# A graph and attention kernel: its input loaded from two queues, its statistics in three batches, and the next stage's first loads issued early

## The chip, the core and the metric

The kernel runs on one core of a Trainium2 chip. Its engines are TensorE (PE, with its weight loads as PEld), VectorE (DVE), ScalarE (ACT), GpSimd (POOL) and SyncE (SP); SP, ACT and POOL also issue DMAs. The metric is the device time of one execution in microseconds, lower being better, as the median of repeated runs.

## The reference

x has 1250 rows of 1024. `src` and `dst` are the ends of 40,000 edges, sorted by `dst`.

```python
xn = _layernorm(x)                                  # (x - mean) / sqrt(var + 1e-5)
# graph part: RMS norm, W_down to 256, attention over the edges, W_up
h  = xn * rsqrt(mean(xn**2) + 1e-6) * rms_w
h  = h @ W_down
xl, xr = h @ Wl, h @ Wr
e  = einsum("ehd,hd->eh", leaky(xl[src] + xr[dst]), att)   # plus a self loop per node
out_gnn = segment_softmax_sum(e, xl[src], dst) @ W_up
# mixing part: linear attention with phi(t) = elu(t) + 1 over 16 heads, W_q, W_k, W_v, W_o
x = x + out_gnn + mix(xn)
# feed-forward part in simulated 4-bit floats
x = x + ffn(_layernorm(x))
```

## The kernel before

The program is five stages, each a block that ends with a barrier of all engines: `prepare`, `score`, `maxima`, `aggregate` and `finish`. Inside a block every engine works through its own list of instructions in order, and the lists meet at semaphores. There is no scheduler: the order is the order of the code.

`prepare` cuts x into ten chunks of 125 rows (x0 to x9 below). SP loads seven of them into `x_rows` (`XB` = 7 slots) and reloads slots for the last three once their transposes are done (L322). For a chunk, DVE takes the moments (`bn_stats`, L596, and `bn_aggr`, L599), ACT the square root (`roots`, L485), DVE the inverse root with one Newton step (`inv_root`, L587 to L591) and the normalised rows (`normalise`, L612). PE transposes them into PSUM (`transposes`, L423), ACT copies the result to `x_hi` (`copy_xt`, L491), and DVE subtracts to get the remainder `x_lo` (`low_part`, L620). PE then multiplies by W_down in three products of high and low parts (`down`, L439 to L441), which need `wd_hi` (ACT, L496) and `wd_lo` (DVE, L683). Two more small products (`xd_transposes`, `left_right`) and DVE's `tables` (L629 to L636) give the rows `xl_rows` that SP stores to DRAM (L332).

The moments and roots go in two batches of five chunks: `statistics(0)` before anything is normalised, `statistics(1)` after `low_part(3)`.

Beside this, the edges are looked at. SP loads `dst_i` and `next_i` ahead of x. DVE checks that `dst` is sorted (L533 to L539, "edge check" below), takes nine counts (L542) and branches over a slow path that sorts. Later it turns the counts into bounds and a table of tiles (L657 to L676, the "bounds block"), POOL gathers the edge lists (L388), and DVE makes the lists of pairs (`pair_lists`).

`score` runs over 81 groups of 512 edges. POOL gathers four rows of `xl_rows` per partition for each group (L872), ACT makes a mask from `local_bc` (`mask`, L967 and L969), PE multiplies it with the targets' rows (L895), DVE and ACT reduce the sum to scores. Between the groups PE works through the mixing part's projections (L912 to L914), whose weights ACT and DVE split into high and low parts (L980, L1065). SP issues the loads: `local_bc` for two groups at a time in two buffers, `w_raw` for one panel at a time in two buffers, and the stores of the gathered rows (`keep`, L819). SP's list for group g is `local(g / 2)` for even g, then `keep(g)`, which waits for that group's gather, then weights.

Of the kernel before, what the change touches and what calls it, by code (L numbers as in the profile page):

```python
# [5 lines left out]
ALU = mybir.AluOpType  # L6
# [28 lines left out]
SLOTS = 5  # L35
PERJ = 10
# [34 lines left out]
def allocate(nc, ctx):  # L71
# [19 lines left out]
    k.s_rows = ctx.enter_context(nc.semaphore("s_rows"))  # L91
    k.s_gath = [ctx.enter_context(nc.semaphore(f"s_gath{i}")) for i in range(SLOTS)]
# [56 lines left out]

def prepare(nc, a, k):  # L150
# [5 lines left out]
    with ExitStack() as ctx:  # L156
# [9 lines left out]
        XB, HB = 7, 5  # L166
        xl_keep = S("xl_keep", [C, NC, XW])
        x_rows = S("x_rows", [C, XB, D])
# [126 lines left out]
        with nc.Block() as block:  # L295
            @block.sync
            def _(sp):
# [6 lines left out]
                for c in range(XB):  # L304
                    sp.dma_start(x_rows[:, c, :], a["x"][C * c:C * c + C, :]).then_inc(s_x[c], 16)
                    if c == HB - 1:
                        for i, name in enumerate(("L0_gnn_rms_w", "L0_mix_bq", "L0_mix_bk", "L0_mix_bv")):
                            sp.dma_start(columns[KC * i:KC * (i + 1), :], a[name].rearrange("(k p) -> k p", p=P)).then_inc(s_col_in, 16)
                        sp.dma_start(att06[:, :], a["L0_gnn_att"].rearrange("(a h) d -> a (h d)", a=1).to_broadcast([P, HID])).then_inc(s_w, 16)
# [23 lines left out]
                sp.wait_ge(s_crow, 48)  # L333
# [64 lines left out]
            def _(pe):  # L398
# [14 lines left out]
                pe.wait_ge(s_col_in, 64)  # L413
                pe.transpose(ps_lr[:, 0:4 * KC], columns[:, :], ident[0:4 * KC, 0:4 * KC]).then_inc(s_col, 1)
                pe.wait_ge(s_cnt, 1)
                pe.matmul(ps_c[:, 0:NC - 1], ones[0:C, :], counts[:, :], start=True, stop=True).then_inc(s_cntp, 1)
# [58 lines left out]
            def _(act):  # L475
                act.dma_start(wd[:, :, :], a["L0_gnn_W_down"].rearrange("(k p) n -> p k n", p=P)).then_inc(s_w, 16)
# [3 lines left out]
                def roots(half):  # L480

                    cs = slice(half * HB, half * HB + HB)
                    for i in range(2):
                        act.wait_ge(s_sq, 2 * half + i + 1)
                        act.activation(sm[:, 2 * i + 1, cs], sm[:, 2 * i, cs], ACT.Sqrt).then_inc(s_root, 1)  # L485

                roots(0)
                def copy_xt(c):
# [5 lines left out]
                    if c == 0:  # L494
                        act.wait_ge(s_wd, KC)
                        act.activation(wd_hi[:, :, :], wd[:, :, :], ACT.Copy).then_inc(s_wdh, 1)  # L496

                def copy_xd(c):
                    act.wait_ge(s_down, c + 1)
                    if c % HB == 0:  # L500
                        act.wait_ge(s_rn, c // HB + 1)
# [20 lines left out]
                for i in range(NC + 4):  # L522
                    if i == HB - 1:
                        roots(1)
# [5 lines left out]
            def _(v):  # L530
                q = Steps(v, s_ov)
                v.wait_ge(s_dsti, 64)
                q.mark(v.tensor_copy(o.dst_f[:, :], o.dst_i[:, :]))  # L533
                q.do(v.tensor_copy(scratch[:, :], o.next_i[:, :]))
                q.do(v.tensor_tensor(scratch[:, :], scratch[:, :], o.dst_f[:, :], ALU.is_lt))
                v.tensor_reduce(o.bad[:, :], scratch[:, :], AX.X, ALU.add).then_inc(s_bad, 1)
                v.wait_ge(s_sum, 1)
# [1435 lines left out]
```

## Time and profile before

| | |
|---|---|
| median of three runs | 1209.0 us (1208.52 to 1209.14) |
| the profiled execution | 1209.75 us, span 1208.0 us |
| end of preparation (the barrier) | 119.9 us |
| score stage | 119.9 to 592 us |
| busy over the whole span | PE 82%, DVE 75%, ACT 49%, POOL 32% |
| busy from 0 to 40 us | PE 3.6 us, DVE 17.2 us of 40 |

Shares of busy time are means over stages. In the first 40 us no engine is full and what counts is what each instruction waited for: in the timelines below the bracket at a row's end is the idle time of the engine just before it, and what ended that. A DMA's row on SP or ACT ("SPq", "ACTq") is its issue, not its transfer.

### The profile page before, as it was taken

What the parts mean: (1) busy time and instruction counts of PE and PEld (TensorE: products, weight loads), DVE (VectorE), ACT (ScalarE), POOL (GpSimd) and SP (SyncE); (2) the same over time, 40 slices, a digit from 0 to 9 for tenths busy, and PEclk for the clock granted to TensorE, in tenths of its full rate; (3) what the DMA queues carried; (4) which work ended last, traced back from release to release, by engine and by line L of the source; (5) the groups of instructions that cost most, each with busy time, mean ns of one, the idle gap of its engine ahead of it and who ended that gap; (6) DMA issues with size and microseconds to landing.
All of it is one profiled execution on the core that took longest, in us unless ns stands there. A gap on an engine that the chain in (4) does not pass through costs nothing. (4 is left out here: it accounts for less than half of the span.)

```text
span 1208.0 us, 16332 instructions
## 1 busy us (share of the span) xinstructions
PE 989.9 (82%) x5021; PEld 802.2 (66%) x5021; DVE 906.9 (75%) x1499; ACT 597.3 (49%) x1346; POOL 389.7 (32%) x383
## 2 busy tenths in 40 slices
PE   0587789999999999999523789888888999999933
PEld 0475789999999999999412667667673344444412
DVE  3797568888878788788863799999952478887892
ACT  0243466675665766666314587786661124332421
POOL 0211777777777777777002000000001000000000
PEclk9899799999999999999755899999897999999966
DMA  4301888888888898888589776666560313332222
GB/s 150 116 18 31 239 259 272 262 268 270 262 264 270 249 293 262 263 277 243 198 132 253 232 247 235 225 216 224 158 210 3 102 52 99 100 75 68 52 34 34
DMA packets 104079, 217.81 MB, mean 180 GB/s; under 512 B 21668, under 2 KB 54013, under 8 KB 103887
## 3 DMA queue, kind: packets, MB, share of 16 engines
q1 hardware_dynamic: 83951, 161.41, 40.1%
q0 software_dynamic: 18464, 53.79, 19.9%
q10 hardware_dynamic: 1584, 1.57, 0.4%
q8 instruction: 47, 0.77, 0.3%
q14 instruction: 33, 0.27, 0.1%
HBM read 156.83 MB, written 70.45 MB: 188 GB/s over the span
## 5 line engine op out<-in xcount | busy, mean ns | idle before, releaser
L872 POOL DMA_INDIRECT score_gath<-xl_rows,misc x324 | 345.8, 1067 | 108.5 <-issue 95.5
L1484 PE MATMUL agg_ps_o<-agg_gath,agg_hot 128*125 128x256 f32 x648 | 194.3, 438 | 35.8 <-DVE agg_hot L1589 35.5
L912 PE MATMUL score_ps_m<-x_hi,score_w_hi 128*128 128x416 f32 (+1 forms) x576 | 208.8, 362 | 0.4 <-DVE score_w_lo L1065 0.4
L913 PE MATMUL score_ps_m<-x_lo,score_w_hi 128*128 128x416 f32 (+1 forms) x576 | 204.2, 354 | 0.0
L914 PE MATMUL score_ps_m<-x_hi,score_w_lo 128*128 128x416 f32 (+1 forms) x576 | 203.8, 354 | 0.0
L1535 ACT ACTIVATE agg_gath<-agg_gath,prob 128x64 f32<-128x64 f32 x648 | 159.2, 338 | 25.1 <-DMA agg_gath<-edge_rows 25.1
L1046 DVE TENSOR_TENSOR score_zb<-score_gath,score_ps_x 128x1024 f32<-128x1024 f32 x81 | 98.8, 1219 | 70.5 <-PE score_ps_x L895 68.1
L1795 PE MATMUL fin_ps_y<-mix_w,phi_c 128*125 128x512 f32 x320 | 143.9, 603 | 3.7 <-DVEq L1905 2.8
L1484 PEld LDWEIGHTS agg_ps_o<-agg_gath,agg_hot 128*125 128x125 f32 x648 | 102.9, 198 | 59.2 <-issue 50.3
L1486 PE MATMUL agg_ps_o<-ext,agg_hot 128*125 128x18 f32 x324 | 121.7, 376 | 0.0
L1795 PEld LDWEIGHTS fin_ps_y<-mix_w,phi_c 128*125 128x125 f32 x320 | 60.9, 191 | 80.8 <-issue 75.6
L895 PE MATMUL score_ps_x<-parts,score_mask_t 125*128 x648 | 92.7, 286 | 22.5 <-ACT score_mask_t L969 22.5
L912 PEld LDWEIGHTS score_ps_m<-x_hi,score_w_hi 128*128 128x128 f32 x576 | 109.5, 190 | 1.9 <-DVE score_w_lo L1065 0.7
L913 PEld LDWEIGHTS score_ps_m<-x_lo,score_w_hi 128*128 128x128 f32 x576 | 109.7, 190 | 1.1
L914 PEld LDWEIGHTS score_ps_m<-x_hi,score_w_lo 128*128 128x128 f32 x576 | 109.2, 190 | 1.4
L895 PEld LDWEIGHTS score_ps_x<-parts,score_mask_t 125*128 125x128 f32 x648 | 89.0, 190 | 25.4 <-issue 25.0
L967 ACT ACTIVATE score_mask_t<-score_local_bc,score_neg_iota 125x512 fp32r<-125x512 bf16 x81 | 58.3, 720 | 91.6 <-DMA score_local_bc<-local_rows 91.6
L1052 DVE TENSOR_TENSOR score_zb<-score_zb,misc 128x1024 f32<-128x1024 f32 x81 | 98.8, 1219 | 3.5 <-ACT score_zb L974 3.5
L1053 DVE TENSOR_REDUCE score_e<-score_zb 128x16 f32<-128x1024 f32 x81 | 98.8, 1220 | 2.8
L1781 POOL DMA_DIRECT2D out<-fin_y x10 | 8.6, 861 | 280.6 <-ACT fin_y L1872 280.6
L1457 POOL TENSOR_TENSOR agg_work<-own_rows,agg_node 125x256 f32<-125x256 f32 x10 | 6.1, 612 | 257.2 <-DVEq L1640 254.3
L974 ACT ACTIVATE score_zb<-score_zb 128x1024 f32<-128x1024 f32 x81 | 85.7, 1057 | 6.0 <-DVE score_zb L1046 5.8
(314 smaller groups left out, 1586.4 us busy)
## 6 DMA issues: line engine op xcount, KB each, us to landing
edge_rows<-score_gath SPq DMA_DIRECT2D x81, 520.0 KB, 3.9
agg_gath<-edge_rows SPq DMA_DIRECT2D x81, 520.0 KB, 3.7
score_local_bc<-local_rows SPq DMA_DIRECT2D x40, 250.0 KB
score_gath<-xl_rows,misc POOLq DMA_INDIRECT x324, 5.0
x_rows<-in_x SPq DMA_DIRECT2D x10, 500.0 KB
xb_rows<-in_x SPq DMA_DIRECT2D x1, 5000.0 KB, 18.0
xb_rows<-in_L_mix_bo POOLq DMA_DIRECT2D x1, 5000.0 KB, 37.0
phi_c<-phi_rows SPq DMA_DIRECT2D x10, 500.0 KB, 3.9
```

What stands on the lines that cost most here:

```text
L872: nc.gpsimd.indirect_dma_start(out=gath[:, g % GS, q, :], out_offset=None, in_=xl_rows, in_offset=bass.IndirectOffsetOnAxis(ap=src_idx[:, ...
L895: m = pe.matmul(ps_x[:, u, q // 2, (q % 2) * HID:(q % 2 + 1) * HID], mask_t[:, u, q * TE:(q + 1) * TE], xr_flat[:, ds(cs[q] * (2 * HID) + ...
L912: pe.matmul(acc, w_hi[:, i % 2, kk, :], x_hi[:, kk, cols], start=(kk == 0), stop=False)
L913: pe.matmul(acc, w_hi[:, i % 2, kk, :], x_lo[:, kk, cols], start=False, stop=False)
L914: mm = pe.matmul(acc, w_lo[:, i % 2, kk, :], x_hi[:, kk, cols], start=False, stop=(kk == KC - 1))
L1046: v.tensor_tensor(zb[:, u, :].rearrange("p (q d) -> p q d", q=GP), gath[:, g % GS, :, 0:HID], ps_x[:, u, :, :].rearrange("p h (q d) -> p ( ...
L1052: own.do(v.tensor_tensor(z, z, att_b[:, :].unsqueeze(1).to_broadcast([P, GP, HID]), ALU.mult))
L1053: own.do(v.tensor_reduce(e16[:, :], zb[:, g % 2, :].rearrange("p (a d) -> p a d", d=DH), AX.X, ALU.add))
L1484: pe.matmul(o_flat[0:C, ds(cs[q] * HID, HID)], lhs.bitcast(F32), gath[:, g % GS, q, 0:HID], start=False, stop=False, skip_group_check=True)
L1486: m = pe.matmul(o_flat[0:C, ds(cs[q] * EXTW + EXTRA, EXTW)], lhs, ext_flat[:, (g * GP + q) * EXTW:(g * GP + q + 1) * EXTW], start=False, s ...
L1535: t = act.activation(part, part, ACT.Copy, scale=k.prob[:, g * GP + q, h:h + 1])
L1795: pe.matmul(ps_y[0:C, half, :], phi_c[:, c % 2, kk, :], mix_w[:, kk, cols], start=(kk == 0), stop=False)
```

## The change

Seven edits are made together.

1. x0 and x2 stay on SP ahead of the small loads, x4 and x6 follow these; x1, x3 and x5 are issued by ACT, x1 and x3 ahead of the weights, x5 behind them.
2. The statistics are split into `moments`, `layer_scale` and `rms_scale`, and go in batches of two, three and five chunks.
3. On DVE, `moments(0)` comes first, then the edge check, then `layer_scale(0)`, the branch, two `normalise`, `rms_scale(0)`, the counts, `low_part(0)`, `moments(1)`, `low_part(1)`, and so on.
4. On ACT, `copy_xt(0)` and `copy_xt(1)` come between the roots, and the copy to `wd_hi` is a step of its own (`high_down`) ahead of `copy_xt(2)`.
5. On PE, the transpose of `columns` and the product for the counts come after `transposes(1)`.
6. `x_rows` is the first tensor of `prepare`, and `w_raw` and `local_bc` of the score stage lie on its place.
7. SP issues the first two loads of `local_bc` and of `w_raw` once all ten chunks are transposed (`s_tr` at 10), ahead of the `xl_rows` stores.

```diff
+def local_load(sp, k, b):
+
+    groups = min(LB, NG - LB * b)
+    flat = k.local_rows.rearrange("(a r) t -> a (r t)", a=1)
+    sp.dma_start(k.local_bc[:, b % 2, 0:groups, :].rearrange("p g t -> p (g t)"),
+                 flat[:, LB * b * GP * TE:(LB * b + groups) * GP * TE].to_broadcast([C, groups * GP * TE])
+                 ).then_inc(k.s_loc[b % 2], 16)
+
+
+def weight_load(sp, a, k, i):
+
+    j, role = PANEL_ITEMS[i]
+    sp.dma_start(k.w_raw[:, i % 2, :, :], a[PANEL_NAMES[role]].rearrange("(k p) o -> p k o", p=P)[:, :, j * P:(j + 1) * P]
+                 ).then_inc(k.s_raw[i % 2], 16)
...
-        XB, HB = 7, 5
+        XB, BATCHES = 7, [(0, 2), (2, 5), (5, NC)]
+        rows_at = -(-nc.sbuf_base // 32) * 32
+        x_rows = S("x_rows", [C, XB, D])
+        k.w_raw = nc.alloc_sbuf_tensor_at("w_raw", [P, 2, KC, P], F32, offset=rows_at)
+        k.local_bc = nc.alloc_sbuf_tensor_at("local_bc", [C, 2, LB, GP * TE], BF16, offset=rows_at + 8 * KC * P)
...
-                for c in range(XB):
+                for c in (0, 2):
                     sp.dma_start(x_rows[:, c, :], a["x"][C * c:C * c + C, :]).then_inc(s_x[c], 16)
...
+                for c in (4, 6):
+                    sp.dma_start(x_rows[:, c, :], a["x"][C * c:C * c + C, :]).then_inc(s_x[c], 16)
...
+                sp.wait_ge(s_crow, 48)
+                sp.wait_ge(s_tr, NC)
+                for b in range(2):
+                    local_load(sp, k, b)
+                    weight_load(sp, a, k, b)
                 for c in range(NC):
                     sp.wait_ge(s_rowx, c + 1)
                     sp.dma_start(xl_rows[C * c:C * c + C, :], xl_keep[:, c, :]).then_inc(s_store[c % 2], 16)
...
+                    if i == 1:
+                        columns_and_counts()
...
+                for c in (1, 3):
+                    act.dma_start(x_rows[:, c, :], a["x"][C * c:C * c + C, :]).then_inc(s_x[c], 16)
                 act.dma_start(wd[:, :, :], a["L0_gnn_W_down"].rearrange("(k p) n -> p k n", p=P)).then_inc(s_w, 16)
...
+                act.dma_start(x_rows[:, 5, :], a["x"][5 * C:6 * C, :]).then_inc(s_x[5], 16)
...
+                root(0, 0)
+                root(0, 1)
+                copy_xt(0)
+                root(1, 0)
+                copy_xt(1)
+                root(1, 1)
+                high_down()
+                for i in range(2, NC + 4):
...
+                moments(0)
+                v.wait_ge(s_dsti, 64)
...
+                layer_scale(0)
+                v.wait_ge(s_sum, 1)
+                v.wait_ge(s_bad, 1)
+                v.tensor_copy(o.unsorted[:, :], ps_c[:, 0:1]).then_inc(s_flag, 1)
+                v.wait_ge(s_flag, 1)
+                with v.If(v.value_load(o.unsorted[0:1, 0:1]) > 0):
...
-                statistics(0)
+                normalise(0)
+                normalise(1)
+                rms_scale(0)
+                for c in range(NC - 1):
+                    q.do(v.tensor_scalar(scratch[:, :], o.dst_f[:, :], float(C * (c + 1)), None, ALU.is_lt, ALU.add,
+                                         accum_out=counts[:, c:c + 1]))
+                v.sem_inc(s_cnt, 1)
+                low_part(0)
+                moments(1)
+                low_part(1)
+                layer_scale(1)
+                for c in range(2, 5):
+                    normalise(c)
+                rms_scale(1)
                 v.wait_ge(s_cntp, 1)
...
-                for c in range(2, HB):
-                    normalise(c)
-                low_part(0)
+                low_part(2)
                 v.wait_ge(s_wdh, 1)
                 v.tensor_tensor(wd_lo[:, :, :], wd[:, :, :], wd_hi[:, :, :].bitcast(F32), ALU.subtract).then_inc(s_wdl, 1)
-                low_part(1)
-                low_part(2)
                 low_part(3)
-                statistics(1)
+                moments(2)
+                layer_scale(2)
...
-                local(0)
-                load_weights(0)
-                local(1)
-                load_weights(1)
                 load_tile(0)
```

The first place is the start of the two queues that load x. These are SP's and ACT's first rows in the kernel before; `wd` and `wlr` are W_down and the pair W_l, W_r, and "x5" at a row's end means five such instructions.

```order
L299 DMA dst_i<-in_dst 125x320
L301 DMA next_i<-in_dst 124x320
L302 DMA next_i<-in_dst 1x319
L303 DMA next_i<-in_dst 1x1
L305 DMA x_rows<-in_x 125x1024 x5
```

```order
L476 DMA wd<-in_L_gnn_W_down 128x8x256
L477 DMA wlr<-in_L_gnn_Wl 128x2x256
L478 DMA wlr<-in_L_gnn_Wr 128x2x256
L485 ACT_TABLE_LOAD
L485 ACTIVATE sm<-sm 125x5 x2
```

And these are the same places in the changed kernel, SP's first and ACT's second.

```order
L325 DMA dst_i<-in_dst 125x320
L327 DMA next_i<-in_dst 124x320
L328 DMA next_i<-in_dst 1x319
L329 DMA next_i<-in_dst 1x1
L331 DMA x_rows<-in_x 125x1024 x2
```

```order
L512 DMA x_rows<-in_x 125x1024 x2
L513 DMA wd<-in_L_gnn_W_down 128x8x256
L514 DMA wlr<-in_L_gnn_Wl 128x2x256
L515 DMA wlr<-in_L_gnn_Wr 128x2x256
L517 DMA x_rows<-in_x 125x1024
L523 ACT_TABLE_LOAD
L523 ACTIVATE sm<-sm 125x2 x2
```

What moved: x1 and x3 now stand first on ACT's queue, x5 stands there behind the weights, and all three are issued ahead of ACT's table load and its first root.

The second place is DVE around the second batch in the changed kernel, from the counts on; in the kernel before, the counts stood ahead of all statistics, and all moments of x0 to x4 in one run.

```order
L706 TENSOR_SCALAR scratch,counts<-dst_f 125x320 x9
L668 TENSOR_TENSOR x_lo<-ps_t,x_hi 128x4x125 x2
L587 BN_STATS stats<-x_rows 125x6 x6
L590 BN_AGGR mean_var<-stats 125x2 x3
L592 TENSOR_SCALAR sm<-mean_var 125x3
L668 TENSOR_TENSOR x_lo<-ps_t,x_hi 128x4x125 x2
L599 RECIPROCAL sm<-sm 125x3
```

What moved: `low_part(0)` and `low_part(1)` (the two rows of `x_lo`) stand on both sides of the moments of x2 to x4.

The third place is DVE around `wd_lo`, in the kernel before and then in the changed one.

```order
L678 TENSOR_SCALAR wd<-wd,rms_col 128x256 x8
L612 TENSOR_SCALAR x_rows<-x_rows,mean_var,rstd 125x1024 x3
L620 TENSOR_TENSOR x_lo<-ps_t,x_hi 128x4x125 x2
L683 TENSOR_TENSOR wd_lo<-wd,wd_hi 128x2048
L620 TENSOR_TENSOR x_lo<-ps_t,x_hi 128x4x125 x6
```

```order
L739 TENSOR_SCALAR wd<-wd,rms_col 128x256 x8
L668 TENSOR_TENSOR x_lo<-ps_t,x_hi 128x4x125 x2
L742 TENSOR_TENSOR wd_lo<-wd,wd_hi 128x2048
L668 TENSOR_TENSOR x_lo<-ps_t,x_hi 128x4x125 x2
L587 BN_STATS stats<-x_rows 125x6 x10
```

What moved: the three `normalise` that stood between `wd` and `wd_lo` are ahead of this place now, and the remainder made there is that of x2 instead of x0.

## Rows read from the trace of the kernel before

**Rows 1.** The page's first line.

```profile
span 1208.0 us, 16332 instructions
```

**Rows 2.** Windows: busy us of each engine, granted clock, DMA share, GB/s.

```profile
9.00:15.00 6.00, 0.56 (x2) 0.50 (x2) 4.61 (x18) 0.00 (x0) 0.00 (x0) 1.00 0.32 128
23.00:29.00 6.00, 0.00 (x0) 0.00 (x0) 1.29 (x2) 0.00 (x0) 0.00 (x0) 1.00 0.32 130
```

**Rows 3.** Transfers, 9 to 15 us: queue (q1 SP, q10 ACT): packets, MB, share.

```profile
q1 hardware_dynamic: 158, 0.63, 25.7%
q10 hardware_dynamic: 147, 0.14, 6.7%
```

**Rows 4.** Transfers by queue, 25 to 29 us.

```profile
q1 hardware_dynamic: 133, 0.52, 32.1%
```

**Rows 5.** Timeline of DVE: start us, us, instruction, [idle before, what ended it].

```profile
9.37 0.33 DVE L533 CAST dst_f<-dst_i 125x320 f32<-125x320 int32 x1 [9.37 <-DMA next_i<-in_dst]
...
11.72 0.16 DVE L539 CAST unsorted<-ps_c 128x1 int32<-128x1 f32 x1 [0.74 <-PE ps_c L401]
...
17.47 1.29 DVE L596 BATCH_NORM_STATS2 stats<-x_rows 125x6 f32<-125x512 f32 x2 [0.95 <-DVE scratch L542]
19.77 1.29 DVE L596 BATCH_NORM_STATS2 stats<-x_rows 125x6 f32<-125x512 f32 x2 [1.01 <-DMA x_rows<-in_x]
...
32.91 1.29 DVE L596 BATCH_NORM_STATS2 stats<-x_rows 125x6 f32<-125x512 f32 x2 [2.50 <-DMA x_rows<-in_x]
...
35.26 0.19 DVE L587 RECIPROCAL sm<-sm 125x5 f32<-125x5 f32 x1 [0.33 <-ACT sm L485]
...
36.90 1.53 DVE L612 TENSOR_SCALAR x_rows<-x_rows,mean_var,rstd 125x1024 f32<-125x1024 f32 x2
...
38.35 0.18 DVE L587 RECIPROCAL sm<-sm 125x5 f32<-125x5 f32 x1
...
39.56 0.17 DVE L657 TENSOR_SCALAR bounds<-ps_c 128x9 f32<-128x9 f32 x1 [0.22 <-DVE rn L591]
...
43.15 2.19 DVE L678 TENSOR_SCALAR wd<-wd,rms_col 128x256 f32<-128x256 f32 x8
...
47.42 1.26 DVE L620 TENSOR_TENSOR x_lo<-ps_t,x_hi 128x500 fp32r<-128x500 f32 x2
48.60 2.28 DVE L683 TENSOR_TENSOR wd_lo<-wd,wd_hi 128x2048 fp32r<-128x2048 f32 x1
```

**Rows 6.** Timeline of ACT.

```profile
45.38 1.91 ACT L496 ACTIVATE wd_hi<-wd 128x2048 fp32r<-128x2048 f32 x1 [4.58 <-DVE wd L678]
47.20 1.05 ACT L491 ACTIVATE x_hi<-ps_t 128x500 fp32r<-128x500 f32 x2
```

**Rows 7.** Timeline of SP: the issue of one load of x.

```profile
7.54 5.80 SPq L305 DMA_DIRECT2D x_rows<-in_x  x1
```

**Rows 8.** Timeline of POOL: the score stage's first operation.

```profile
119.88 0.27 POOL L866 TENSOR_SCALAR score_neg_iota<-part_iota 125x1 f32<-125x1 f32 x1 [4.46 <-POOLq L295]
```

**Rows 9.** Timeline of ACT in the score stage: the masks of groups 0, 4 and 6.

```profile
125.69 0.72 ACT L967 ACTIVATE score_mask_t<-score_local_bc,score_neg_iota 125x512 fp32r<-125x512 bf16 x1 [11.12 <-DMA score_local_bc<-local_rows]
...
150.20 0.72 ACT L967 ACTIVATE score_mask_t<-score_local_bc,score_neg_iota 125x512 fp32r<-125x512 bf16 x1 [6.47 <-DMA score_local_bc<-local_rows]
...
164.78 0.72 ACT L967 ACTIVATE score_mask_t<-score_local_bc,score_neg_iota 125x512 fp32r<-125x512 bf16 x1 [1.60 <-DMA score_local_bc<-local_rows]
```

**Rows 10.** Timeline of PE in the score stage: groups 0, 4 and 6.

```profile
127.21 2.07 PE L895 MATMUL score_ps_x<-parts,score_mask_t 125*128 x8 [13.13 <-ACT score_mask_t L969]
...
151.72 1.26 PE L895 MATMUL score_ps_x<-parts,score_mask_t 125*128 x8 [0.80 <-ACT score_mask_t L969]
...
166.30 1.59 PE L895 MATMUL score_ps_x<-parts,score_mask_t 125*128 x8 [4.39 <-ACT score_mask_t L969]
```

**Rows 11.** Timeline of SP in the score stage: the third and fourth load of local_bc.

```profile
143.15 0.33 SPq L813 DMA_DIRECT2D score_local_bc<-local_rows  x1
...
154.99 1.04 SPq L813 DMA_DIRECT2D score_local_bc<-local_rows  x1
```

More of the change, by code:

```diff
@@ L35 @@
 SLOTS = 5
+LB = 2
 PERJ = 10
@@ L91, in allocate @@
     k.s_rows = ctx.enter_context(nc.semaphore("s_rows"))
+    k.s_loc = [ctx.enter_context(nc.semaphore(f"s_loc{i}")) for i in range(2)]
+    k.s_raw = [ctx.enter_context(nc.semaphore(f"s_raw{i}")) for i in range(2)]
     k.s_gath = [ctx.enter_context(nc.semaphore(f"s_gath{i}")) for i in range(SLOTS)]
@@ L412, in _, with columns_and_counts @@
                 pe.wait_ge(s_const, 6)
[L413 to L416, printed above, removed]
+                def columns_and_counts():
+                    pe.wait_ge(s_col_in, 64)
+                    pe.transpose(ps_lr[:, 0:4 * KC], columns[:, :], ident[0:4 * KC, 0:4 * KC]).then_inc(s_col, 1)
+                    pe.wait_ge(s_cnt, 1)
+                    pe.matmul(ps_c[:, 0:NC - 1], ones[0:C, :], counts[:, :], start=True, stop=True).then_inc(s_cntp, 1)
                 def transposes(c):
@@ L478, in _, with root @@
                 act.dma_start(wlr[:, :, HID:], a["L0_gnn_Wr"].rearrange("(k p) n -> p k n", p=P)).then_inc(s_w, 16)
[L480 to L487, printed above, removed]
+                act.dma_start(x_rows[:, 5, :], a["x"][5 * C:6 * C, :]).then_inc(s_x[5], 16)
+                def root(n, i):
+                    cs = slice(*BATCHES[n])
+                    act.wait_ge(s_sq, 2 * n + i + 1)
+                    act.activation(sm[:, 2 * i + 1, cs], sm[:, 2 * i, cs], ACT.Sqrt).then_inc(s_root, 1)
                 def copy_xt(c):
@@ L493, in copy_xt, with high_down @@
                     t.then_inc(s_xt, 1)
[L494 to L496 removed]
+                def high_down():
+                    act.wait_ge(s_wd, KC)
+                    act.activation(wd_hi[:, :, :], wd[:, :, :], ACT.Copy).then_inc(s_wdh, 1)
                 def copy_xd(c):
                     act.wait_ge(s_down, c + 1)
[L500 to L501 removed]
+                    for n, (first, _) in enumerate(BATCHES):
+                        if c == first:
+                            act.wait_ge(s_rn, n + 1)
                     if c >= 2:
@@ L530, in _ @@
             def _(v):
[L531 to L537, printed above, removed]
-                v.wait_ge(s_bad, 1)
-                v.tensor_copy(o.unsorted[:, :], ps_c[:, 0:1]).then_inc(s_flag, 1)
@@ L594, in statistics, with moments @@
+                q = Steps(v, s_v)
+                def moments(n):
+                    first, end = BATCHES[n]
+                    for c in range(first, end):
                         v.wait_ge(s_x[c], 16)
@@ L605, in statistics, with rms_scale @@
                     q.do(v.tensor_scalar(sm[:, 2, cs], sm[:, 6, cs], 1e-6, None, ALU.add))
-                    for c in range(half * HB, half * HB + 2):
-                        normalise(c)
-                    inv_root(1, rn[:, cs])
+                    v.sem_inc(s_sq, 1)
+                def rms_scale(n):
+                    inv_root(n, 1, rn)
                     v.sem_inc(s_rn, 1)
+                moments(0)
+                v.wait_ge(s_dsti, 64)
+                oq.mark(v.tensor_copy(o.dst_f[:, :], o.dst_i[:, :]))
@@ L758, in sem @@
             return ctx.enter_context(nc.semaphore("score_" + name))
+        early = sb("early", [P, 8 * KC * P // 4 + 2 * LB * GP * TE // 2])
+        w_raw, local_bc = k.w_raw, k.local_bc
         gath = sb("gath", [P, GS, GP, XW])
@@ L782, in score @@
         s_kept = [sem(f"s_kept{i}") for i in range(GS)]
-        s_loc = [sem(f"s_loc{i}") for i in range(2)]
+        s_loc, s_raw = k.s_loc, k.s_raw
         s_mt = sem("s_mt")
@@ L789, in score @@
         s_sc = sem("s_sc")
-        s_raw = [sem(f"s_raw{i}") for i in range(2)]
         s_whi = sem("s_whi")
```

141 lines of the change are left out of this document (65 added, 76 removed).

## The prediction

> **What bounds the kernel now.** The page first: the profiled execution has a span of 1208.0 us [rows 1] inside a time of 1209.75 us; the median of the three timed runs is 1209.0 us, so what is worked out from the trace is added to 1209.0. The change touches the first 120 us (preparation) and the first loads of the stage after it (scores), so I read the windows of the start, then its transfers by queue, then the timeline of each engine in order of time.
>
> The windows show what sets the pace at the very start. While x is being loaded the DMA engines are busy 0.32 of their time and move 128 to 130 GB/s, whether one queue moves or two [rows 2]. 0.32 of 16 is 5.1: a load of 125 rows keeps five engines busy, and they are full. How two queues share these five is in the transfers by queue: from 9 to 15 us the SP queue moved 158 packets and the ACT queue 147, one for one, although those of SP are nearly all x rows of 4 KB (0.63 MB) and those of ACT weight pieces of 1 KB (0.14 MB) [rows 3]. On five engines these are 25 pairs a microsecond, 0.2 us a pair. With SP alone 133 packets go in 4 us [rows 4], 0.15 to 0.156 us for a row of x, which leaves 0.044 us for a 1 KB piece.
>
> Then VectorE (DVE). It does the edge check and the nine counts before any x is there (9.37 to 16.5 us), waits for x0 to x4 with little to do, and from the arrival of x4 at 32.91 it runs almost without a gap to the end of `wd_lo` at 50.9 [rows 5]. PE's first `down` waits for that. From there to the barrier at 119.9 [rows 8] every engine does the same work in the same order in both versions (low_part(3), five chunks of statistics, then the steady chunks). So preparation ends later or earlier by as much as the end of `wd_lo` moves, and that is the term to work out.
>
> **The change, part by part.**
>
> *x from two queues.* x0, the first chunk that DVE waits for, stands on SP behind dst_i and next_i. On each of the engines that is 25 + 31 = 56 packets of 1280 B. In the kernel before, ACT's queue beside it holds only 1 KB pieces (1536 over 16 engines, 96 each); now it holds x1 and x3 ahead of them, 50 packets of 4 KB per engine. With one packet for one, SP's 56 small packets let all 50 big ones and 6 weight pieces through, and x0's own 25 are paired with 25 weight pieces. The price of a 1280 B packet is not seen alone; I take 0.06 us (0.05 to 0.07, between the 1 KB piece and a third of an x row, rounded up). The sum before is then 56 x 0.06 + 96 x 0.044 + 50 x 0.156 = 15.4 us up to the last packet of x1, from the first packets at 2.3 us 17.7; its statistics start at 19.77 [rows 5], so 2.1 us lie between the last packet and the start. Now, up to the last packet of x0: 56 x 0.06 + 50 x 0.156 + 31 x 0.044 + 25 x 0.156 = 16.5 us; 2.3 + 16.5 + 2.1 = **20.9 us**. By the same prices x0 was there at about 15.3 before. x1 comes at about 10 us, but DVE asks for x0 first. Bounds: if the queues took turns by bytes, 42 big packets would go before x0's end instead of 50 and 31 pieces, 18.4 us; if weight traffic on the other engines slows the first 5 us by a third, 22.5 us.
>
> The rows show five busy engines, not which five, and no load of 125 rows has gone from ACT's queue. The Trainium skill, "DMA: Bandwidth & Descriptors", section "Why a DMA increments its semaphore by 16 and not by 1", says that a copy is spread over the largest number up to 16 that divides its rows, and that from SP and ACT alike these are the lowest-numbered engines; its section "Rules for kernel authors" adds that spreading DMAs over issuing engines gains no bandwidth. By that the two queues share the same five and x0 comes at 20.9; the trace's 0.32 agrees with the five, and no run here yet shows the sharing between two x loads. That they are five others is a rival below.
>
> *The statistics in three batches.* With x0 late, the rest of DVE's queue is strung behind it. The other chunks are no longer waited for: x0 to x5, weights and lists together take 31.5 us by the prices above, so x4 is there by 36 us, and DVE comes to it at 39. Durations, start to start, from [rows 5]: moments(0), two chunks at 1.2 each and aggregates 0.6: 3.0. Edge check 1.6 (from 9.37 to 0.74 before 11.72). layer_scale(0) 1.65 (35.26 to 36.90); its root on ACT lies under the edge check. `unsorted` and counts 4.9 (11.72 to 16.5), the branch 0.95 (the idle at 17.47). Two normalise 1.45, rms_scale 1.2 (38.35 to 39.56), low_part(0) 1.2 (47.42 to 48.60). Sum 15.95: DVE is at moments(1) at 36.9. Then moments(1) 4.2; low_part(1) 1.2, but ahead of it a new wait: copy_xt(1) on ACT is now queued behind root(1, 0), which waits for moments(1): 0.25 + 0.2 + 1.05 = 1.5 of idle; layer_scale(1) 1.65; three normalise 2.1; rms_scale 1.2; the bounds block 3.6 (39.56 to 43.15); wd 2.1; then a wait for copy_xt(2), which is queued on ACT behind high_down: 1.9 and 1.05 [rows 6], with hand-over 3.05; low_part(2) 1.2; wd_lo 2.25. Sum 24.05. Edge check, branch and counts (7.4 us) were hidden under the wait for x and now lie on the path; low_part(1) and (2) have moved ahead of wd_lo (2.4); and both waits are new, since the old wait for high_down was filled by normalise and low_part(0).
>
> End of wd_lo: 20.9 + 15.95 + 24.05 = 60.9 us against 50.9: **+10.0 us** (with x0 at 18.4: +7.5; at 22.5: +11.6).
>
> *Hidden edits.* PE's columns and counts product moves behind transposes(1); what is queued behind it, transposes(2), needs normalise(2), which is later on DVE anyway. POOL's six row gathers start later with `tile_i`, at about 51 us, take some 10 us, and pair_lists needs them near 90: cover of 25 us. SP's reloads of x7 to x9 have over 10 us to spare. The four early loads stand behind the last transposes on SP, with the xl_rows stores queued behind them; xl_keep holds all ten chunks, so nobody but the barrier waits for a store, and the last one is due some 20 us later. Without that cover they would cost their four issues, 1.7 us.
>
> *The score stage's early loads.* Before, ACT's first mask waits 11.12 us for local_bc, and PE starts at 127.21 [rows 9, 10], 7.3 us after the barrier. Now both buffers are full at the barrier; POOL's small operation of 0.3 us [rows 8] and the two mask operations, 1.5 us from 125.69 to 127.21, remain, so PE starts about 5.5 us sooner. But it then runs into the next loads. local(2) is issued on SP only behind the store of group 3, that is after that group's gather, at 143.15, and lands for the mask at 150.20; local(3), behind group 5's store and a weight load, is issued at 154.99 and is there at 164.78 [rows 9, 11]. POOL issues the gathers one after another from the barrier on, without a wait for PE in this stretch; they do not come sooner. PE waited 0.80 us at 151.72 and 4.39 at 166.30 for these two masks [rows 10]; starting 5.5 us sooner it would wait 6.3 and 4.4 us. What stays is what less traffic gives: 2 x (250 + 512) KB have left the stage's first microseconds. Bounds: 0, and 5.5 + 0.8 + 4.4 = 10.7 us if both waits vanish. I take 0.6 us, near the lower end, since both waits hang on gathers that do not move: **-0.6 us**.
>
> Sum: 1209.0 + 10.0 - 0.6 = **1218.4 us**.
>
> **Rivals.**
> 1. *ACT's queue has five engines of its own for 125 rows* (or turns that favour SP). For it: no row shows such a load from ACT. Against it: nothing shows a second queue opening engines either, the rate being 128 to 130 GB/s with one or two. x0 would meet only weight pieces as before and land at about 15.3: +4.4 in preparation, 1212.8 us. Even x0 with its engines to itself (3.4 + 3.9 + 2.3 + 2.1 = 11.7) gives +0.8 and no gain, because 40 us of DVE work follow it.
> 2. *The early start is kept* (the other side). Less traffic lets gathers 3 and 5 and the two local loads land so much sooner that PE never waits: up to -10.7. For it: local(2) takes 7 us and local(3) 9.8 from issue to use. Against it: the gathers' issue. It gives 1208.3 us with x0 at 20.9 and 1205.8 with x0 at 18.4; it decides the sign from the point where PE keeps more than preparation loses, 7.5 to 10 us.
> 3. *ACT is held by its own issues.* ACT's sixth DMA (x5) stands ahead of its first root; SP's issue of one x load took 5.80 us with others outstanding [rows 7]. If x5 is taken only after 24 us, root(0, 0) and all behind it are late: +3 to +5, 1221.4 to 1223.4 us.
>
> **How the numbers follow.** Forecast, x0 at 18.4 to 22.5 and most of the early start lost (1215 to 1221 us): 0.60. Rival 1 and what lies between it and the forecast (1211.5 to 1215): 0.15. Rival 2: 0.15, of it 0.07 within 0.2% (2.4 us, about what a measurement of this kernel can tell from no change) and 0.08 below. Rival 3: 0.10. The range of 1211.5 to 1222 us holds the first two and half of rival 3, 0.80. Faster 0.08; same 0.08, with the last of rival 1; slower 0.84.
>
> **What would show it.** Right: DVE's first statistics at about 21 us, x1's with no wait behind them; moments(1) with no DMA wait; idles of 1.5 and 3 us on DVE ahead of low_part(1) and low_part(2), both ended by ACT's x_hi; first `down` at about 61 us; the barrier at about 130; PE's first score matmul some 1.8 us after it, and waits of 4 us or more on the masks of groups 4 and 6. Wrong: first statistics at 16 us or sooner (the sharing of the engines), or PE without such waits after its early start (the score stage's term).

## The result, and the profile after

The changed kernel takes 1226.6 us (median of ten executions, 1222.1 to 1231.2) beside 1209.1 us for the kernel before on the same chip: a ratio of 1.0133, with a 95% interval of 1.0108 to 1.0158. Two more measurements of the same kernel, below, give 1.0154 and 1.0148. The mean of the three, 1.0145, is 17.5 us. The prediction said 1218.4 with a range to 1222: the right side, but 8 us too little and outside the range.

The profiled execution is of no help at first sight. It took 1218.2 us, almost what was predicted, and is shorter than every timed one. Its preparation shows the predicted steps nearly one by one. The first fence is the page's first line, the second the timeline of DVE (start, duration, in brackets the idle time before and what ended it), answering to [rows 1, 5].

```profile
span 1216.2 us, 16352 instructions
```

```profile
21.34 2.47 DVE L587 BATCH_NORM_STATS2 stats<-x_rows 125x6 f32<-125x512 f32 x4 [21.34 <-DMA x_rows<-in_x]
...
24.48 0.33 DVE L619 CAST dst_f<-dst_i 125x320 f32<-125x320 int32 x1
...
28.78 1.54 DVE L660 TENSOR_SCALAR x_rows<-x_rows,mean_var,rstd 125x1024 f32<-125x1024 f32 x2 [0.85 <-DVE unsorted L626]
...
37.42 3.65 DVE L587 BATCH_NORM_STATS2 stats<-x_rows 125x6 f32<-125x512 f32 x6
...
42.94 1.26 DVE L668 TENSOR_TENSOR x_lo<-ps_t,x_hi 128x500 fp32r<-128x500 f32 x2 [1.28 <-ACT x_hi L528]
...
57.92 1.27 DVE L668 TENSOR_TENSOR x_lo<-ps_t,x_hi 128x500 fp32r<-128x500 f32 x2 [2.93 <-ACT x_hi L528]
59.10 2.28 DVE L742 TENSOR_TENSOR wd_lo<-wd,wd_hi 128x2048 fp32r<-128x2048 f32 x1
68.41 1.27 DVE L668 TENSOR_TENSOR x_lo<-ps_t,x_hi 128x500 fp32r<-128x500 f32 x2 [7.03 <-ACT x_hi L528]
69.59 6.02 DVE L587 BATCH_NORM_STATS2 stats<-x_rows 125x6 f32<-125x512 f32 x10
```

DVE has nothing to do for 21.34 us, since x0 isn't there. Then everything is strung behind it: the edge check at 24.48, the branch's 0.85, moments(1) without a DMA wait at 37.42, the two new waits of 1.28 and 2.93 us on ACT's copies, and `wd_lo` ends at 61.38 instead of 50.88. The kernel before has the wait ahead of the last remainder too, 4.49 us long and behind two more remainders; counted from the end of `wd_lo` that remainder starts 6.8 us later there and 7.0 here.

The score stage, answering to [rows 8 to 11]: one row of POOL (the barrier), three of ACT, four of PE and two of SP.

```profile
130.73 0.27 POOL L914 TENSOR_SCALAR score_neg_iota<-part_iota 125x1 f32<-125x1 f32 x1 [4.44 <-POOLq L321]
```

```profile
131.03 0.72 ACT L1015 ACTIVATE score_mask_t<-local_bc,score_neg_iota 125x512 fp32r<-125x512 bf16 x1 [5.60 <-POOL score_neg_iota L914]
...
160.36 0.72 ACT L1015 ACTIVATE score_mask_t<-local_bc,score_neg_iota 125x512 fp32r<-125x512 bf16 x1 [9.21 <-DMA local_bc<-local_rows]
...
174.62 0.72 ACT L1015 ACTIVATE score_mask_t<-local_bc,score_neg_iota 125x512 fp32r<-125x512 bf16 x1 [1.32 <-DMA local_bc<-local_rows]
```

```profile
132.56 2.07 PE L943 MATMUL score_ps_x<-parts,score_mask_t 125*128 x8 [7.61 <-ACT score_mask_t L1017]
...
161.88 2.07 PE L943 MATMUL score_ps_x<-parts,score_mask_t 125*128 x8 [4.83 <-ACT score_mask_t L1017]
...
176.14 1.34 PE L943 MATMUL score_ps_x<-parts,score_mask_t 125*128 x8 [1.46 <-ACT score_mask_t L1017]
...
201.52 1.87 PE L943 MATMUL score_ps_x<-parts,score_mask_t 125*128 x8 [3.14 <-ACT score_mask_t L1017]
```

```profile
138.60 15.60 SPq L873 DMA_DIRECT2D edge_rows<-score_gath  x4
154.24 0.37 SPq L161 DMA_DIRECT2D local_bc<-local_rows  x1
```

PE starts 1.8 us after the barrier instead of 7.3. The third load of local_bc is issued 23.5 us after the barrier (154.24 less 130.73), before it was 23.3 (143.15 less 119.88): it hangs on the gathers, as predicted, and PE waits for its mask.

In this one execution preparation ends 10.85 us later, and the masked matmuls of group 12 start 83.6 us after the barrier, in the kernel before 81.2. So the profile accounts for the prediction's sum and not for the 17.5 us. Those were looked for with sixteen runs, each timed beside the kernel before.

### The profile page after: what moved, and what is told of

The parts are those of the page before. It is cut to its first block and busy times, and to the rows that moved or that the text cites. A ratio compares the mean times of both kernels' runs of the same rounds, so it can differ in the third digit from the quotient of the medians.

```text
span 1216.2 us, 16352 instructions
## 1 busy us (share of the span) xinstructions
PE 985.9 (81%) x5021; PEld 799.7 (66%) x5021; DVE 908.2 (75%) x1513; ACT 597.4 (49%) x1348; POOL 389.0 (32%) x383
## 5 line engine op out<-in xcount | busy, mean ns | idle before, releaser
L1532 PE MATMUL agg_ps_o<-agg_gath,agg_hot 128*125 128x256 f32 x648 | 189.1, 428 | 40.2 <-DVE agg_hot L1637 39.7
L1532 PEld LDWEIGHTS agg_ps_o<-agg_gath,agg_hot 128*125 128x125 f32 x648 | 99.9, 193 | 63.6 <-issue 55.5
L1015 ACT ACTIVATE score_mask_t<-local_bc,score_neg_iota 125x512 fp32r<-125x512 bf16 x81 | 58.3, 719 | 88.7 <-DMA local_bc<-local_rows 83.1
## 6 DMA issues: line engine op xcount, KB each, us to landing
xb_rows<-in_x SPq DMA_DIRECT2D x1, 5000.0 KB, 17.3
```

The costliest lines, as they stand in the source:

```text
L1532: pe.matmul(o_flat[0:C, ds(cs[q] * HID, HID)], lhs.bitcast(F32), gath[:, g % GS, q, 0:HID], start=False, stop=False, skip_group_check=True)
```

## The experiments

### Which half of the change: repeat, score stage alone, preparation alone, one queue

e1 is the changed kernel itself. e2 is the kernel before with edits 6 and 7, of which this is the core; in e3, the changed kernel, the three lines of the loop stand at the head of the score stage instead:

```diff
+                sp.wait_ge(s_tr, NC)
+                for b in range(2):
+                    local_load(sp, k, b)
+                    weight_load(sp, a, k, b)
```

e4 is the changed kernel with all of x on SP:

```diff
-                for c in (0, 2):
+                for c in range(5):
...
-                for c in (4, 6):
+                for c in (5, 6):
...
-                for c in (1, 3):
-                    act.dma_start(x_rows[:, c, :], a["x"][C * c:C * c + C, :]).then_inc(s_x[c], 16)
...
-                act.dma_start(x_rows[:, 5, :], a["x"][5 * C:6 * C, :]).then_inc(s_x[5], 16)
```

> The changed kernel once more, unaltered, for a second profile. Its profiled execution took 1218.2 us while the median of its timed executions was 1226.6, so some 8 us of an ordinary execution are not in that profile. Theory A (the prediction's sum, +10 in preparation and about 0 in the score stage, is whole, and the 8 us are spread over the program): the new profile shows the barrier at 130 to 131 us again and the rest of the difference in no one stage. Theory B (PE's early start in the score stage is paid back with a loss): barrier at 130 to 131, and the last score matmul 8 us or more later than the 594.5 us of the first profile. Theory C (the x loads from two queues land at different times in different executions): barrier 5 to 9 us later than 130.7.

Measured: 1.0154 (1.0124 to 1.0184). Barrier at 132.02 in its profile, last score matmul 8.5 us later than in the first profile. That is what theory B said of the score stage, with a barrier that is 1.3 us later than in the first profile.

> The kernel before with the early loads of the score stage alone (edits 6 and 7). By the prediction's term -0.6 us, bounds 0 to -10.7 (1198 to 1209). Theory B (the early start costs the score stage more than it gives, which fills the 8 us between the profile and the median): +5 to +9 us, 1214 to 1218. Theory C (the 8 us come from the x loads): between -1 and +2, 1208 to 1211.

Measured: 1.0006 (0.998 to 1.0032). The early loads alone neither gain nor lose. Theory B, that they cost 5 to 9 us by themselves, falls.

> The changed kernel with the first loads of local_bc and of w_raw issued in the score stage again, after the barrier, as in the kernel before (edit 7 undone; the tensors keep their new place). By the prediction's terms +10 us on the kernel before, 1219. Theory B (the score stage's early start costs 5 to 9 us): 1219, below the changed kernel by that much. Theory C (x loads or batches): 1226 to 1228, level with the changed kernel or 0.6 above it.

Measured: 1.0126 (1.009 to 1.0162), with the barrier at 131.98. All or nearly all of the loss is there without the early loads, so it lies in edits 1 to 5: edit 6 is in e2 as well.

> The changed kernel with x0 to x6 all loaded by SP in the old order, nothing of x on ACT's queue (edit 1 undone). By the prediction x0 lands at 15 to 17 us instead of 21 and the first batch starts that much earlier, with a wait for x4 in the second: 36.9 - 4.5 = 32.4 us for its place on DVE, where x4 comes at 32.9; so -4 us on the changed kernel, 1222 to 1223 beside 1226.6. If ACT's queue had engines of its own (rival 1): no change or slower. Theory C (two queues are the source of the missing 8 us): 1214 to 1219.

Measured: 1.0104 (1.0071 to 1.0137), 5 us below the changed kernel (1.0145 less 1.0104 of 1209). DVE in its profile:

```profile
14.39 1.28 DVE L584 BATCH_NORM_STATS2 stats<-x_rows 125x6 f32<-125x512 f32 x2 [14.39 <-DMA x_rows<-in_x]
19.37 1.29 DVE L584 BATCH_NORM_STATS2 stats<-x_rows 125x6 f32<-125x512 f32 x2 [3.69 <-DMA x_rows<-in_x]
...
34.25 3.65 DVE L584 BATCH_NORM_STATS2 stats<-x_rows 125x6 f32<-125x512 f32 x6
...
55.94 2.28 DVE L739 TENSOR_TENSOR wd_lo<-wd,wd_hi 128x2048 fp32r<-128x2048 f32 x1
```

Without x1 and x3 on ACT's queue x0 is there at 14.39 instead of 21.34, and x1 at 19.37. Of the 7 us that x0 gains, 3.2 arrive at `wd_lo`, since the batch also needs x1. Rival 1 (ACT's queue has engines of its own) falls. But 12.6 of the 17.5 us remain with x on one queue: the larger part of the loss comes with the other edits of preparation, the batches and the order on DVE, ACT and PE.

### Is a late preparation enough: a delay, and small operations

Both edit DVE's list in the kernel before. e5, and later g4:

```diff
                 statistics(0)
+                for i in range(22):
+                    q.do(v.tensor_scalar(scratch[:, :], o.dst_f[:, :], float(i), None, ALU.is_lt, ALU.add,
+                                         accum_out=cmp9[0:C, 0:1]))
```

e6:

```diff
+                for i in range(14):
+                    q.do(v.tensor_copy(cmp9[0:C, 0:1], o.dst_f[:, i:i + 1]))
                 statistics(0)
```

> The kernel before with nothing of the change, but 22 more counts (0.53 us each, 11.7 us) on DVE between the first statistics and the bounds block: preparation ends as late as in the changed kernel, by another cause. In the runs so far the changed order cost 16 to 18 us, of which 11 to 13 at the barrier and 4 to 7 inside the score stage. Theory D (the score stage takes longer whenever preparation ends late, or PE has stood idle longer before it): 1209 + 11.7 + 4 to 7 = 1225 to 1228. Theory E (the longer score stage belongs to the changed order of instructions itself): 1209 + 11.7 = 1220 to 1222.

Measured: 1.0102 (1.007 to 1.0135), 12 us, with the barrier at 132.05. A delay passes through to the end about as it is; theory E.

> The kernel before with 14 copies of one column (0.2 us each, 3 us) on DVE ahead of the first statistics, where DVE waits for x for over 10 us: as many instructions more as DVE has in the changed kernel, hidden in a wait. Theory F (the place of DVE's instructions in memory, not their time, lengthens the score stage): 1213 to 1216. Theories D and E: no difference, 1208 to 1210.

Measured: 0.9986 (0.9958 to 1.0014). Theory F falls. Its profile taught something else: it happened to catch an execution of 1216.7 us, 6 above the kernel's median, with the barrier at 120.50 and 471.6 us from there to the last score matmul, where the profile of before has 462.3. The score stage's length differs by some 9 us between executions of much the same program, and the profile on which the prediction rests has the shortest of all with two buffers.

### The order on DVE, and the five engines

e7 is the changed kernel, with the edge check, the branch and the counts (the middle left out here) ahead of the moments:

```diff
-                moments(0)
                 v.wait_ge(s_dsti, 64)
...
+                moments(0)
+                layer_scale(0)
```

In e8 (the kernel before) and f3 (the changed one) each load of x is cut in two, and DVE waits for both:

```diff
+    eng.dma_start(x_rows[0:112, slot, :], a["x"][C * c:C * c + 112, :]).then_inc(sem, 16)
+    eng.dma_start(x_rows[112:C, slot, :], a["x"][C * c + 112:C * c + C, :]).then_inc(sem, 16)
```

> The changed kernel with the edge check, the branch and the counts ahead of the first moments again, under the wait for x0 (edit 3 partly undone). By the prediction's prices 7.4 us leave the path behind x0: the end of wd_lo at 54 us instead of 61.4, 1219 to 1220 beside 1226.6. If the place of these operations costs nothing since DVE waits elsewhere: 1226.

Measured: 1.0103 (1.0072 to 1.0133), 5 us below the changed kernel; the end of `wd_lo` at 58.91, so 2.5 and not 7.4 us earlier there; the other half of the 5 us is within what the score stage's length differs by itself. Two rows of DVE say why no more arrives:

```profile
16.47 0.33 DVE L618 CAST dst_f<-dst_i 125x320 f32<-125x320 int32 x1 [16.47 <-DMA next_i<-in_dst]
...
24.74 2.47 DVE L587 BATCH_NORM_STATS2 stats<-x_rows 125x6 f32<-125x512 f32 x4
```

The edge check has its data at 16.47, in the kernel before at 9.37 [rows 5]; what differs in the queues between the two is x1, x3 and x5 on ACT's, so the loads of dst_i and next_i, too, are held up by x1 and x3. Most of the cover under which the check lay before is gone for it as well.

> The kernel before with each load of x cut into 112 and 13 rows. In the traces a load of 125 rows kept 0.32 of the DMA engines busy (five of 16). If the number of rows is what sets that, 112 = 7 x 16 rows keep all 16 busy: x4 lands near 15 us instead of 32.9, DVE is at the first statistics after the counts (17.5 us) and 6.5 us later at the aggregates, 24 instead of 34.2 us: about -10, 1199 us. If the five engines come from something else: 1209 or a little more, for ten DMAs more.

Measured: 0.9931 (0.9903 to 0.9959), 8 us faster than the kernel before. The windows of its start (busy us of PE, PEld, DVE, ACT, POOL, granted clock, DMA share, GB/s):

```profile
2.00:8.00 6.00, 0.00 (x0) 0.00 (x0) 0.00 (x0) 1.28 (x1) 1.81 (x7) 1.00 1.04 291
8.00:14.00 6.00, 0.56 (x2) 0.50 (x2) 2.46 (x8) 0.00 (x0) 0.00 (x0) 1.00 1.05 256
```

In the second row loads of 112 rows keep all engines busy (87.5% of their time is SP's queue alone), where those of 125 kept 0.32 from 9 to 15 us [rows 2]. All five chunks are there when DVE comes to them at 18.79, and the barrier is at 111.54.

> The changed kernel with each load of x cut into 112 and 13 rows, still from two queues. By the prediction x0 is late because x1 and x3 share five engines with it; with 16 engines the first 3 MB go at 250 to 290 GB/s (as in the kernel before with the same cut), x0 lands near 10 to 12 us instead of 21.3, and 40 us of DVE work follow it: -9 to -11 on the changed kernel, 1216 to 1218. If x0 is late for another reason (ACT's queue served first): 1224 to 1227.

Measured: 1.008 (1.0057 to 1.0103), 8 us below the changed kernel. DVE's first statistics:

```profile
16.28 2.47 DVE L593 BATCH_NORM_STATS2 stats<-x_rows 125x6 f32<-125x512 f32 x4 [16.28 <-DMA x_rows<-in_x]
```

x0 is there at 16.28, 5 us earlier, not 9 to 11: x1, x3 and weights still go beside it, on engines that all are full now (DMA share 0.94 and 1.08 in the same two windows). That x0 is late by sharing engines holds; its gain was half of what was expected. And f3 is 18.0 us slower than e8 (0.0149 of 1209), as far apart as the changed kernel and the kernel before: more engines for x help both orders alike and take nothing off their difference.

### The masks: five buffers for local_bc

The same edit on e2 (f1), on the changed kernel (f2), and on e2 with the loads cut in two (f4). Each load now brings one group instead of two, and is issued four groups ahead:

```diff
-LB = 2
+LB, LBUF = 1, 5
...
-                    if g % LB == 0 and g // LB >= 2 and g < NG:
-                        local(g // LB)
+                    if g >= 1 and g + LBUF - 1 < NG:
+                        local(g + LBUF - 1)
```

> The kernel before with the early loads, and with local_bc in five buffers of one group each instead of two of two: the first five are loaded ahead of the barrier, and later ones are issued four groups ahead, so no mask hangs on a gather. The prediction held that PE's earlier start is lost because the masks of groups 4 and 6 are bound to gathers. If so (theory G) PE keeps 5.5 us and the mask waits go too, of which PE had 22.5 us in the kernel before (13.1 of them at the start): -8 to -14 on the kernel before, 1196 to 1202. If the gathers themselves set the pace (theory H: 5.1 to 5.3 us of issues per group against 5.6 us of PE), the waits move from the masks to the gathered rows: 0 to -4, 1206 to 1210.

Measured: 0.9954 (0.9933 to 0.9975), 5.6 us faster than the kernel before, between the two theories. The early start is lost here too, on another load. ACT and PE:

```profile
161.08 1.06 ACT L998 ACTIVATE score_w_hi<-w_raw 128x1024 fp32r<-128x1024 f32 x1 [10.36 <-DMA w_raw<-in_L_mix_Wq]
```

```profile
164.50 2.07 PE L913 MATMUL score_ps_x<-parts,score_mask_t 125*128 x8 [10.08 <-ACT score_mask_t L987]
```

ACT stands before the third panel of weights, with the mask of the next group queued behind it. The gain comes later: of all PE waits between 190 and 580 us none is for a mask any more.

> The changed kernel with the same five buffers. Theory G: 8 to 14 us below the changed kernel's 1226.6, 1213 to 1219. Theory H: 1222 to 1227. If the 4 to 6 us which the changed kernel loses beyond its later barrier lie in waits on the masks, the gain here is larger than that of the same edit on the kernel before.

Measured: 1.0059 (1.004 to 1.0079), 10.4 us below the changed kernel (0.0086 of 1209), where the same edit gave e2 6.3 (1.0006 less 0.9954). With the masks freed the two orders are 1.0059 less 0.9954 apart, 12.7 us, as much as the delay alone costs.

> The kernel before with x cut into 112 and 13 rows and with the five buffers of local_bc loaded early: the two gains have no instruction in common, so they should add: -8 to -10 from preparation and what the first kernel of this call gives; by theory G 1187 to 1194, by theory H 1197 to 1202.

Measured: 0.9882 (0.9856 to 0.9907), median 1195.9 us, 14 us faster than the kernel before: the fastest of all, and about the sum of its two parts (8 and 5.6).

### The rest: equal barriers

g1 is e5 and e2 together. g2 is the changed kernel with another order on ACT:

```diff
                 copy_xt(0)
-                root(1, 0)
                 copy_xt(1)
+                root(1, 0)
                 root(1, 1)
+                copy_xt(2)
                 high_down()
...
-                        if 0 <= i - lag < NC:
+                        if 0 <= i - lag < NC and (i, lag) != (2, 0):
```

> The kernel before with the 22 counts on DVE (preparation as late as in the changed kernel) and with the early loads of the score stage: what the changed kernel has, without its order on DVE and without its two queues. If the 3 to 5 us beyond the barrier come from the early loads after a late preparation: 1226 to 1228, level with the changed kernel. If they belong to the changed order, or are chance: the sum of the two edits as measured alone, +12.3 and +0.7, 1223.

Measured: 1.0121 (1.0092 to 1.015), 14.6 us, or 1223.6 on 1209. That is the sum of the two edits (1223) rather than the changed kernel's 1226 to 1228, but the interval holds both.

> The changed kernel with copy_xt(1) ahead of the second batch's first root and copy_xt(2) ahead of the copy to wd_hi on ACT: the two new waits of DVE, 1.28 and 2.93 us in its profile, have nothing to wait for. wd_lo still needs wd_hi, which is there 1.9 us after wd: so -1.3 for the first and -0.8 to -2.2 for the second, 2 to 3.5 us below the changed kernel. If the waits are cover for something else: no difference.

Measured: 1.012 (1.0085 to 1.0155), 3 us below the changed kernel. The end of `wd_lo` is at 57.94 instead of 61.38. DVE:

```profile
41.62 1.26 DVE L669 TENSOR_TENSOR x_lo<-ps_t,x_hi 128x500 fp32r<-128x500 f32 x2
...
53.59 1.25 DVE L669 TENSOR_TENSOR x_lo<-ps_t,x_hi 128x500 fp32r<-128x500 f32 x2
55.65 2.29 DVE L743 TENSOR_TENSOR wd_lo<-wd,wd_hi 128x2048 fp32r<-128x2048 f32 x1 [0.80 <-ACT wd_hi L534]
```

Both waits are gone and 0.80 us for `wd_hi` has come: the two new waits cost what the prediction gave them.

> The changed kernel beside the next one on one chip. Its barrier is at 130.7 to 132.0 us in the profiles so far, 11 to 12 us later than before, and its median 1226.6 to 1227.5. If the 3 to 5 us beyond the barrier are real: 4 to 5 us above the next kernel. If they are chance: level with it within 2.

> The kernel before with the 22 counts once more: the same barrier (132.05 us) as the changed kernel by another cause, and a median of 1223 so far.

Measured: 1.0148 (1.0119 to 1.0176) and 1.0113 (1.0081 to 1.0145), with barriers at 131.48 and 132.17 in their profiles. Taken with the earlier measurements of the same kernels, the changed kernel is at 1.0145 and the delay at 1.0108: 4.5 us apart at equal barriers. With e3 and g1, whose barriers are the same, counted in (1.0140 and 1.0112), it is 3.4. The profiles of these seven runs put it into the score stage: from the barrier to the last masked matmul it takes 463.7, 471.0, 471.8 and 473.3 us in the four of the changed order and 466.2, 465.9 and 467.4 in the three with the delay, 470.0 and 466.5 on the mean; all that follows takes 621 to 625 us in both. What lengthens the stage shows in the waits of PE between 190 and 580 us, one row of each kernel (waiter, releaser: us in total, times, longest): before, changed, the repeat, g3_again, e5_delay, g4_delay_again.

```profile
PE score_ps_x L895 <- ACT score_mask_t L969: 4.1, 4, 1.5
```

```profile
PE score_ps_x L943 <- ACT score_mask_t L1017: 6.2, 4, 3.1
```

```profile
PE score_ps_x L943 <- ACT score_mask_t L1017: 10.5, 6, 2.5
```

```profile
PE score_ps_x L943 <- ACT score_mask_t L1017: 11.1, 8, 3.4
```

```profile
PE score_ps_x L898 <- ACT score_mask_t L972: 4.8, 5, 1.7
```

```profile
PE score_ps_x L898 <- ACT score_mask_t L972: 6.7, 5, 2.1
```

PE is nearly full in this stretch, so such a wait isn't made up. In the changed kernel such waits amount to 6 to 11 us (in e3, with the same order, to 10.9), with the delay to 5 to 7, in the kernel before to 4; the changed kernel's first profile, the one of 1218.2 us, has the least of its three. But e6, of the old order, has 7.8 in its long execution.

Some of these waits cost more than themselves, by PE's granted clock. In the profile of g3_again:

```profile
409.57 0.35 PE L962 MATMUL score_ps_m<-x_hi,score_w_lo 128*128 128x416 f32 x1
413.34 1.63 PE L943 MATMUL score_ps_x<-parts,score_mask_t 125*128 x8 [3.43 <-ACT score_mask_t L1017]
414.77 0.55 PE L960 MATMUL score_ps_m<-x_hi,score_w_hi 128*128 128x416 f32 x1
...
417.67 0.36 PE L960 MATMUL score_ps_m<-x_hi,score_w_hi 128*128 128x418 f32 x1
```

After the wait of 3.43 us the granted clock is 0.50 from 414.0 to 417.4, and half of that time is lost on top. An estimate from all fifteen profiles with two buffers: the stage less PE's idle time, less half of PE's busy time at 0.50, is 440.5 to 442.8 us, where the stage itself is 462 to 473. So nearly all of its spread is idle time of PE and the slower clock.

## Why the prediction was wrong

**x from two queues: right.** x0 was predicted at 20.9 us (its terms add up to 16.4 and not 16.5, and to 18.2 and not 18.4 for the lower bound, which changes nothing) and came at 21.34, at 21.97 in e1. The second queue cost more than its prices said, 7.0 us and not 5.6, since with one queue x0 came at 14.39 and not at 15.3. e4 shows that x1 and x3 on ACT's queue cause it, and e7 that they delay the small loads ahead of x0 as well. With x going from both queues the DMA share is 0.40 from 8 to 14 us, little above the 0.32 of one, so the two share engines. Five busy engines for 125 rows and all of them for 112 is also the rule of the Trainium skill, "DMA: Bandwidth & Descriptors", section "Why a DMA increments its semaphore by 16 and not by 1"; e8's 1.04 beside 0.32 agrees with it.

**The chain behind x0: right.** 40 us were predicted from x0 to the end of `wd_lo`, 40.04 are in the profile (61.38 less 21.34). The counts and the branch on the path, and both new waits, are there with their sizes. ACT held by its issues (rival 3): its sixth issue was over at 20.23 and its first root ran at 24.43, waiting for DVE; it didn't happen.

**To the barrier: mis-sized.** The prediction let the end of `wd_lo` pass to the barrier unchanged, +10.0, since every engine does the same work from there on. Over the profiles the end of `wd_lo` moved by 11.1 us (mean of 61.38, 62.01, 61.61, 61.48 and 61.45 in five kernels of the changed order, beside 50.88, 50.78, 50.46 and 49.98 in four of the old). The barrier moved by 12.8 (131.7 beside 118.9). The part behind `wd_lo` follows PE's granted clock, which wasn't the same in all executions of the old order. Windows of the kernel before and of e2 (the clock is the third number from the right):

```profile
45.00:60.00 15.00, 10.76 (x71) 10.43 (x72) 10.51 (x16) 6.02 (x10) 7.70 (x6) 0.68 0.43 98
60.00:75.00 15.00, 11.80 (x72) 9.93 (x71) 13.76 (x41) 4.97 (x14) 0.74 (x1) 0.89 0.02 3
```

```profile
45.00:60.00 15.00, 10.87 (x80) 10.54 (x81) 11.36 (x17) 6.23 (x10) 7.61 (x6) 1.00 0.46 98
60.00:75.00 15.00, 11.79 (x80) 9.46 (x80) 13.76 (x40) 6.22 (x18) 1.14 (x2) 1.00 0.02 3
```

The kernel before had 0.68 and 0.89 there, means over its two levels of 1.2 and 2.4 GHz, and its barrier at 119.88; e2 had the upper level throughout and its barrier at 117.95, with the same work and `wd_lo` done 0.1 us apart. From 75 to 90 us both have 1.00, and all five kernels of the changed order 0.89. Of these nine profiles and the three with the delay only e2 and f1 have 1.00 in all three windows, and only they take 67.2 us from the end of `wd_lo` to the barrier; the others take 69.0 to 70.8, those with the delay 69.4 to 69.5. So most of the 1.7 us is the clock of two executions and not the changed order.

**The early loads: right for their own stretch.** PE's start 1.8 us after the barrier, the third load still bound to the gathers, and the wait for its mask came as described, with 4.83 and 1.46 us in place of 6.3 and 4.4 and another 3.14 at group 10. The masked matmuls of group 12 start 80.9 to 84.1 us after the barrier in nine kernels with two buffers and early loads and 79.8 to 82.8 in six without. So nothing stays of the early start, near the -0.6, and rival 2 falls: e2 has no gain.

**The rest of the score stage: the step that failed.** The prediction's score term was -0.6 for the whole stage. It held the hundreds of microseconds after the start equal in both kernels, by one profile in which PE waits 4.1 us for masks. The runs show 3.4 to 4.5 us more in the changed kernel than in one with the same barrier, and f2 against f1 that they are gone when masks don't hang on gathers. That they lie in the waits on masks and the clock behind them is supported by the profiles and by f2; with intervals of 2 to 4 us on each ratio and profiles of single executions it is not proof. Why the changed order meets more of these waits, or whether it only happened to in these executions, stays open: the early loads alone (e2), the delay alone (e5, g4) and the number of DVE's instructions (e6) don't do it, nothing later in the program differs in order, and two variants of the changed order, e7 and f3, have short stages (465.9 and 465.5 us).

Put together: 11.1 to the end of `wd_lo`, 1.7 to the barrier, 0 at the start of the score stage, 4.5 in the rest of it, 17.3 of the 17.5 measured. The 4.5 is itself a difference of two measured times, so the sum is no check of it; what can be checked is the delay, which has its barrier 13.2 us later and costs 13.0. Of the 8 us by which the prediction fell short, 2.8 are in preparation (12.8 for 10.0) and about 5 in the score stage (4.5 for -0.6).

## What to carry to other kernels

Before a load is moved to a second queue, look at how many engines it keeps busy: here two queues shared five engines, and a first chunk with small loads ahead of it arrived after chunks that nobody asked for yet; cutting 125 rows into 112 and 13 was worth 8 us without moving anything. Look also at what lay under the wait for that chunk: with x on one queue again, the new order still cost 12.6 us, with the edge check, the branch and the counts now in the chain behind x0. Starting an engine early gains nothing when the loads behind the early ones are still released by something that didn't move. A stage that one engine nearly fills and in which loads are issued just in time has a length of its own in every execution; a prediction from one profile needs that spread, here some 10 us, in its range. Where that engine's clock falls after a wait, the wait costs more than its length.

## What was not expected of the hardware

With two buffers the score stage took 462 to 473 us from the barrier to its last masked matmul in fifteen profiles, with the same instructions in the same order but for its first four loads; with five buffers of one group and the same bytes to load, 457 to 464 in three. The granted clock over the same 15 us of preparation was 0.68 in one execution and 1.00 in another, and one wait of 3.43 us in the score stage was followed by 3.4 us at 0.50.
